# Key-value state product as eight 32-row products into the diagonal blocks, and the state updated from PSUM without a mask

### What does this kernel compute?

```python
qk = jnp.einsum('hsd,htd->hst', qh, kh) / np.sqrt(DH)     # DH = 32
C = qk * D_mat
normalizer = jnp.maximum(jnp.abs(C.sum(axis=-1, keepdims=True)), jnp.exp(-max_log_D))
h = jnp.einsum('hst,htd->hsd', C / (normalizer + EPS), vh)
```

### Which lines change?

The key-value product of four heads, one product of 128 output rows by 132 columns, becomes four products of 32 output rows by 33 columns, each written into its head's diagonal block in PSUM. The rest of the region is set to zero once, ahead of the slots, by a VectorE memset for which TensorE waits. So the mask, its three constants and the masked copy `Ut` go, and the state update reads PSUM directly. The factor `SCALE` moves into the column weights that the keys' partner is multiplied by.

```diff
         def b_s_pe(pe, t):
...
                 for g in range(2):
-                    mm = nc.tensor.matmul(bank[:, 4 + g, UO:UO + HG * DV], kw[u % 2][:, g * P:(g + 1) * P],
-                                          vv(u)[:, g * HG * DV:(g + 1) * HG * DV], start=True, stop=True)
+                    for j in range(HG):
+                        hd = g * HG + j
+                        mm = nc.tensor.matmul(bank[DH * j:DH * (j + 1), 4 + g, UO + DV * j:UO + DV * (j + 1)],
+                                              kw[u % 2][:, DH * hd:DH * (hd + 1)], vv(u)[:, DV * hd:DV * (hd + 1)],
+                                              start=True, stop=True)
             mm.then_inc(b_s, 1)
...
                 ub = bank[:, 4:6, UO:UO + HG * DV]
-                mask = blkm[:, :].unsqueeze(1).to_broadcast([P, 2, HG * DV])
+                ge(dve, b_h, t)
                 if c == 0:
-                    ge(dve, b_h, t)
-                    V.scalar_tensor_tensor(St[0][:, :, :], ub, SCALE, mask, ALU.mult, ALU.mult).then_inc(b_st, 1)
+                    V.tensor_copy(St[0][:, :, :], ub).then_inc(b_st, 1)
                 else:
-                    V.scalar_tensor_tensor(Ut[:, :, :], ub, SCALE, mask, ALU.mult, ALU.mult).then_inc(b_ut, 1)
                     if t == 1:
                         ge(dve, s_dec, 16 * HG)
-                    ge(dve, b_ut, b * 2 + c)
-                    ge(dve, b_h, t)
                     for g in range(2):
                         ins = V.scalar_tensor_tensor(St[c % 2][:, g, :], St[1 - c % 2][:, g, :], dec[:, b, g, c:c + 1],
-                                                     Ut[:, g, :], ALU.mult, ALU.add)
+                                                     ub[:, g, :], ALU.mult, ALU.add)
                     ins.then_inc(b_st, 1)
...
+            V.memset(bank[:, 4:6, UO:UO + HG * DV], 0.0).then_inc(b_uz, 1)
...
+            pe.wait_ge(b_uz, 1)
             b_s_pe(pe, 0)
...
-                    nc.scalar.copy(dst, src).then_inc(g_cols, 1)
+                    nc.scalar.activation(dst, src, ACT.Copy, scale=SCALE).then_inc(g_cols, 1)
```

More of the change, by code:

```diff
@@ L78, in build @@
         bank = ctx.enter_context(nc.psum_tensor("bank", [P, 8, 512], F32))
-        rowj = sb("rowj", [P, P]); rowjb = sb("rowjb", [P, P], BF16); pairj = sb("pairj", [P, HALF]); pcol = sb("pcol", [P, 1]); blk = sb("blk", [P, HG * DV])
+        rowj = sb("rowj", [P, P]); rowjb = sb("rowjb", [P, P], BF16); pairj = sb("pairj", [P, HALF]); pcol = sb("pcol", [P, 1]);
         tokp1 = sb("tokp1", [P, NT])
@@ L85, in build @@
         maskb = sb("maskb", [P, P], BF16); sel12 = sb("sel12", [12, HG])
-        selt = sb("selt", [12, HG]); blkm = sb("blkm", [P, HG * DV]); blkt = sb("blkt", [P, HG * DV])
+        selt = sb("selt", [12, HG]);
         eps_c = sb("eps_c", [P, 1]); neps_c = sb("neps_c", [P, 1]); revj = sb("revj", [P, NE]); one_c = sb("one_c", [P, 1])
@@ L113, in build @@
         kw = [attn(f"kw{w}", [P, D]) for w in range(2)]; St = [attn(f"St{w}", [P, 2, HG * DV]) for w in range(2)]
-        Ut = attn("Ut", [P, 2, HG * DV])
         n1 = attn("n1", [P, NH]); n2 = attn("n2", [P, NH]); n3 = attn("n3", [P, NH])
@@ L162, in build @@
         b_dl = sem("b_dl"); b_s = sem("b_s"); b_D = sem("b_D"); b_C = sem("b_C")
-        b_kw = sem("b_kw"); b_ut = sem("b_ut"); b_st = sem("b_st")
+        b_kw = sem("b_kw"); b_uz = sem("b_uz"); b_st = sem("b_st")
         b_h = sem("b_h"); b_n = sem("b_n"); b_ho = sem("b_ho")
@@ L199, in consts_pool @@
                            allow_small_or_imprecise_dtypes=True).then_inc(s_iota, 1)
-            nc.gpsimd.iota(blk[:, :].rearrange("p (h e) -> p h e", e=DV), [[DH, HG], [0, DV]], base=0,
-                           channel_multiplier=0, allow_small_or_imprecise_dtypes=True).then_inc(s_iota, 1)
             nc.gpsimd.iota(tokp1[:, :], [[P, NT]], base=1, channel_multiplier=1,
@@ L209, in consts_pool @@
                 nc.gpsimd.memset(asb[w][:, :, :], 1.0).then_inc(s_mz, 1)
-        NCONST = 16
+        NCONST = 13
         def consts_dve(dve):
@@ L217, in consts_dve @@
             nc.vector.memset(onesb[:, :], 1.0).then_inc(s_const, 1)
-            dve.wait_ge(s_iota, 5)
+            dve.wait_ge(s_iota, 4)
             nc.vector.tensor_copy(rowjb[:, :], rowj[:, :]).then_inc(s_const, 1)
@@ L223, in consts_dve @@
             nc.vector.tensor_scalar(maskb[:, :], rowj[:, :], pcol[:, 0:1], NEG, ALU.is_lt, ALU.mult).then_inc(s_const, 1)
[L224 to L227, removed]
+            dve.wait_ge(s_const, 9)
             nc.vector.tensor_tensor(selt[:, :], identf[0:12, 0:4], identf[0:12, 4:8], ALU.add).then_inc(s_const, 1)
-            dve.wait_ge(s_const, 13)
+            dve.wait_ge(s_const, 10)
             nc.vector.tensor_tensor(sel12[:, :], selt[:, :], identf[0:12, 8:12], ALU.add).then_inc(s_const, 1)
```

### What does the profiler show before the change?

How to read it: one execution, slowest core, us unless ns; L and a number is a source line. 1 busy time by engine, 2 the same in 40 slices (tenths; PEclk the granted TensorE clock), 3 DMA queues, 4 the chain that set the end, 5 groups by cost and what they waited for, 6 DMA issues and landing times.

```text
span 788.5 us, 17816 instructions
## 1 busy us (share of the span) xinstructions
PE 678.9 (86%) x6018; PEld 545.5 (69%) x6018; DVE 527.2 (67%) x1389; ACT 386.1 (49%) x973; POOL 404.8 (51%) x402
## 2 busy tenths in 40 slices
PE   1983889998899874068999999999999999999993
PEld 1541556665566663047998989988989899889893
DVE  8716899899998877964555565555555555655551
ACT  3533677777777763154344444343444443434441
POOL 5024499897989991021244453453444535444423
PEclk9995655557655655569999999999999999999997
DMA  9813789986998861173597897897988977969752
GB/s 283 270 37 122 198 267 263 297 280 208 298 300 254 269 209 54 29 307 108 166 289 238 265 281 253 232 315 213 281 259 245 291 253 234 315 200 305 231 147 49
DMA packets 85817, 179.70 MB, mean 228 GB/s; under 512 B 14881, under 2 KB 48546, under 8 KB 85730
## 3 DMA queue, kind: packets, MB, share of 16 engines
q1 hardware_dynamic: 63202, 140.10, 56.2%
q0 software_dynamic: 13824, 18.43, 10.8%
q10 hardware_dynamic: 8704, 20.06, 6.5%
HBM read 140.93 MB, written 38.67 MB: 228 GB/s over the span
## 4 chain that ended last, share of the span: by engine, by line
PE 57%; POOL 20%; issue 9%; DVE 9%; ACT 2%; DMA 2%; SPq 1%; POOLq 0%; DVEq 0%; ACTq 0%
PE bank L1096 49%; POOL whl L483 8%; POOL x L717 3%; POOL x L720 3%; POOL vp L561 3%; POOL qE L577 2%; PE bank L304 2%; PE bank L1090 2%; PE bank L307 2%; POOL kw L569 2%; DVE R L991 1%; PE bank L317 1%; DMA EB<-e_d 1%; DVE Qe L988 1%; PE bank L734 1%
## 5 line engine op out<-in xcount | busy, mean ns | idle before, releaser
L1096 PE MATMUL bank<-xh,w 128*128 128x256 bf16 (+1 forms) x1760 | 268.2, 263 | 9.7 <-DVE xl L1152 5.7
L1078 POOL DMA_INDIRECT out<-res,TS x72 | 115.4, 1603 | 214.9 <-DVE res L1213 130.9
L1096 PE MATMUL bank<-xl,w 128*128 128x256 bf16 (+1 forms) x880 | 222.5, 263 | 0.0
L1169 ACT ACTIVATE sg<-bank 128x256 f32<-128x256 f32 (+1 forms) x240 | 86.8, 362 | 230.3 <-PE bank L1096 226.6
L1096 PEld LDWEIGHTS bank<-xh,w 128*128 128x128 bf16 x1760 | 165.5, 98 | 28.5 <-issue 11.9
L1199 DVE TENSOR_TENSOR hf<-sg,bank 128x256 f32<-128x256 f32 (+1 forms) x200 | 78.9, 394 | 122.5 <-ACT sg L1169 117.4
L1096 PE MATMUL bank<-w,hh 128*128 128x256 bf16 x864 | 140.0, 273 | 0.0
L483 POOL TENSOR_TENSOR whl<-wst,whl 128x408 bf16<-128x408 f32 x96 | 94.0, 1006 | 61.2 <-ACT whl L468 61.1
L1069 POOL DMA_INDIRECT xg<-y_d,TG x72 | 72.7, 1010 | 79.0 <-DVE TS L1026 48.4
L1096 PE MATMUL bank<-w,hlo 128*128 128x256 bf16 x360 | 98.1, 273 | 0.0
L1163 ACT CAST hh<-hf 128x256 bf16<-128x256 f32 (+1 forms) x240 | 90.4, 377 | 12.9 <-DVE hf L1201 11.6
(11 more groups left out here) (222 smaller groups left out, 1107.4 us busy)
## 6 DMA issues: line engine op xcount, KB each, us to landing
w<-w_d SPq DMA_DIRECT2D x40, 1408.0 KB
w<-w_d SPq DMA_DIRECT2D x40, 768.0 KB
wst<-in_wts SPq DMA_DIRECT2D x32, 612.0 KB, 4.7
w_d<-whl ACTq DMA_DIRECT2D x32, 612.0 KB, 6.7
vb<-in_kv SPq DMA_DIRECT2D x8, 528.0 KB, 5.4
xa<-in_x SPq DMA_DIRECT2D x8, 512.0 KB, 8.5
kT<-in_kv SPq DMA_DIRECT2D x8, 512.0 KB, 8.9
xc<-in_x SPq DMA_DIRECT2D x8, 512.0 KB, 7.7
```

The costliest lines, as they stand in the source:

```text
L1078: nc.gpsimd.indirect_dma_start(out, bass.IndirectOffsetOnAxis(ap=TS[:, c0:c0 + 1], axis=0), res[w][:, j, :], None, bounds_check=TOK - 1, o ...
L1096: mm = nc.tensor.matmul(dst, l, r, start=(n == 0), stop=(n == len(pairs) - 1))
L1169: nc.scalar.activation(sg[m % 2][0:K, 0:N], bank[0:K, 2 + (NM * w + m) % 4, 0:N], ACT.Silu).then_inc(f_sg, 1)
```

### How fast was the old version?

| | |
|---|---|
| Median of 3 runs | 788.55 us (786.97 to 788.75) |
| Profiled execution, its own time | 790.31 us |
| Span of its trace | 788.5 us |
| Busy share of the span: PE, DVE, ACT, POOL | 86%, 67%, 49%, 51% |
| L499, the key-value product | 96 records, 80.1 to 284.2 us |
| L609 (masked product, 16 times), L615 (state update, 32 times) | 86.6 to 286.0 us |

### What was expected?

TensorE was taken to bound slots at half clock, VectorE's order at higher clock until GpSimd limits. About 2 us from TensorE plus 3.5 from VectorE made 5.5 us less: 783 us, range 772 to 792.

### What happened to the run time?

The kernel now needs 1.1% less time.

The changed kernel takes 779.28 us (14 runs, 776.75 to 786.0) against 788.57 us before (14 runs): 9.3 us less, a ratio of 0.989 with a 95% interval of 0.9873 to 0.9907. The forecast was 783 us, 5.5 us less.

A forecast was written before the change was run, and what follows sets the result against it.

The forecast's parts named there:

- Which engine sets the pace: In the slots: TensorE, busy 27.93 of 28 us, at half clock; VectorE's own order at a higher clock.
- TensorE's term: Key-value product: 1.25 us becomes about 1.1; 0.15 us counts only at half clock, about 2 us over 12 products.
- the equal-columns estimate: Key-value product: eight new products load 256 weight columns and stream 264, as many as before, so about 1.1 us.
- the exception: Key-value product: the eight products could overlap, as the scores do; then the group is nearer 0.5 us.
- VectorE's term: 16 slots: masked copy's 0.42 us goes, two updates fall from 0.63 to 0.29 us each; 1.1 us a slot.
- GpSimd as the next limit: In the slots not at half clock: GpSimd, busy 22.7 to 25.0 of 28 us, cuts VectorE's 8.8 us to 3.5.
- 17.6 us of VectorE time: VectorE's whole saving in the 16 slots of second and third chunks, at 1.1 us a slot.
- The feared way to slower: Key-value product: weight loads do not shrink with columns; group 2.0 us instead of 1.25, near 800 us; slower 0.18.

### Why was the prediction right in direction and range and 3.8 us short?

**The main cause.** The slots got shorter, because the change relieved both limits that they had. A lap is the time from one chunk's normalisation on VectorE to that of the chunk four later. Before, the two limits lay within 0.6 us of each other: TensorE at half clock (a lap of 27.85 us, TensorE busy 27.79) and, at a higher clock, VectorE and GpSimd together (27.31 us, neither of them full alone). TensorE's eight small products now overlap and take 0.38 us instead of 1.04, and VectorE does 1.0 us less in a slot with a state update. A full lap is now 26.45 us at either clock, set by GpSimd, busy for 26.14 of it. Over the slots that is 10.1 us of the traced span. TensorE's part alone, with the masked copy kept, took 785.67 us, 3.0 less than before. VectorE's part alone, with the full-size products kept, took 784.65 us, 4.0 less. A further 1.0 us came from the set-up. These add up to 8.0 of the 9.3 us; the rest lies within the intervals of the two runs, or comes from the two parts together. The forecast 5.5 us was 2 for TensorE and 3.5 for VectorE: of the 3.8 us that it missed, 1.0 is TensorE's part, 0.5 VectorE's, 1.0 the set-up, and 1.3 is not divided.

**Which engine sets the pace: right.** The prediction said that TensorE sets it at half clock and VectorE's own order at a higher one. With VectorE's part alone, a lap at a clock of 0.69 fell to 26.45 us and the laps at 0.50 took 27.19 to 27.74 us with TensorE busy throughout. It put too much on VectorE alone: with a third of GpSimd's weight split left out, the kernel before took 784.19 us, 4.5 less, so GpSimd had a share in the pace already, in part through VectorE, whose split of the scores fell from 979 to 789 ns beside it.

**TensorE's term: mis-sized, and near the mark by luck.** The prediction took the eight products at about 1.1 us, because they load and stream as many columns as the two they replace, and named 0.5 us as the case in which they overlap. Measured from the group's start to the next product, two took 1.04 us and eight take 0.38 us, a saving of 0.66 us, not 0.15. (The 1.25 us that it set against 1.1 is the modelled busy time, which runs past the start of the next product.) With all eight written to the same 32 output rows, the group took 1.02 us: the equal-columns estimate is right for products in a row, and the overlap of the four row groups is the difference. The Trainium skill, in "TensorEngine Tiling (Array Packing)", section "Key Properties", says that different tiles can load weights and multiply in parallel; the two group times agree, with a factor of 2.7. The prediction had the hint in front of it: the scores, eight products on 32 rows each, streamed 1024 columns in about the time in which the two full products streamed 264. It left this as the exception when it was the rule. It also took half of the slots to run at half clock. From 130 to 280 us of the trace before the granted clock averages 0.58, which between the levels 0.5 and 1 is about 0.84 of the time at half clock. With both put right the term would be 24 x 0.84 x 0.66 = 13 us (an estimate), which VectorE and GpSimd, nearly full themselves, cut to the 3.0 us that this part brought alone. That it lies close to the forecast 2 us is luck.

**VectorE's term: right in size.** Forecast 1.1 us a slot, measured 1.0: the masked copy of 0.42 us is gone and each update fell from 628 to 344 ns (forecast 290). The update had two SBUF operands and took 351 to 1045 ns while GpSimd worked; with one operand in PSUM it takes 340 to 352 ns in every slot. The Trainium skill, in "SBUF — State Buffer", section "Who interferes with whom", says that a VectorE instruction with two SBUF inputs contends with a GpSimd instruction that reads SBUF, and that one with at most one SBUF input, outside VectorE's two-port modes, does not; the spread of this line before and after agrees. The forecast kept 3.5 us of it; alone it brought 4.0. The 3.5 was chosen and not worked out, so that closeness is partly luck too.

**GpSimd as the next limit: right.** The prediction cut VectorE's gain at GpSimd's busy time. That limit, and TensorE in the laps at half clock, are why 17.6 us of VectorE time became 4.0 when VectorE's part was made alone: its lap at 0.69 stopped at 26.45 us with GpSimd busy for 26.14. In the changed kernel GpSimd runs almost without a gap:

```profile
144.19 0.72 POOL L576 TENSOR_TENSOR qE<-qT,EB 128x256 f32<-128x256 f32 x1
144.87 0.68 POOL L560 TENSOR_TENSOR vp<-vb,vp 128x264 bf16<-128x264 f32 x1
145.51 0.72 POOL L712 TENSOR_TENSOR x<-x,lsg 128x256 f32<-128x256 f32 x1
146.31 1.06 POOL L715 TENSOR_TENSOR x<-x,xc 128x256 f32<-128x256 f32 x1
147.34 3.24 POOL L479 TENSOR_TENSOR whl<-wst,whl 128x408 bf16<-128x408 f32 x3
150.53 0.62 POOL L568 TENSOR_TENSOR kw<-vb,col 128x256 f32<-128x256 f32 x1
```

These are GpSimd's instructions in the changed kernel: start, us, instruction; each starts within 0.1 us of the end of the one before. With a third of the weight split left out of the changed kernel, it took 770.88 us, a further 8.4 us. Part of VectorE's saving also went back: its split of the scores, two SBUF operands beside a GpSimd that now hardly pauses, rose from 979 to 1112 ns, and fell to 861 ns when that third was left out; GpSimd's addition of the residual rose from 892 to 1041 ns.

**What it left out.** The three mask constants were called part of the change but not priced. They stood ahead of the count for which TensorE waits before its first product, which starts at 11.63 us before and 10.34 us after. In the traces of the four kernels that keep the constants VectorE's first gate operation starts at 58.70 to 59.92 us, in the three without them at 58.13 to 58.61, so about 1.0 us of it is still there when the gates begin.

**The feared way to slower.** It was that weight loads do not shrink with their columns, so that the group would take 2.0 us; 24 groups at 0.75 us more are 18 us, so about 806 us rather than the 800 that it named. With all eight written to the same 32 rows, and so with no overlap between row groups, the group took 1.02 us.

**What stays open.** How much of TensorE's part is left once VectorE's part is in: 0.8 us with all eight products written to the same 32 rows (780.05 us), 4.4 us with the two full products kept (784.65 us, less 1.0 us of constants). The granted clocks of those runs differ, 0.835 to 0.855 and 0.819 to 0.849, and the runs at lower clocks mostly took longer, which fits a group that costs more there; no run held the clock fixed, so it stays open how much of the difference that explains.

### What carries over to other kernels?

Where several engines are each within about a tenth of a lap, price a change on every one of them and take the laps at low and at high clock apart; a gain on one engine ends at the next one's busy time, here 26.14 of 26.45 us on GpSimd. A block-diagonal result can be made by products that write only the blocks: on this shape eight products with outputs in four row groups cost 0.38 us where two full ones cost 1.04, and the mask and its pass go as well. An operand moved from SBUF to PSUM can be worth more than its element count says, where GpSimd works beside VectorE: on average 628 to 344 ns here, while the fastest of the updates with both operands in SBUF took 351.

### What did the runs show of the hardware that was not expected?

The records of single products do not show whether they overlap. One record of the eight products has a median of 246 ns with outputs in four row groups and 243 ns with all in one, while the group takes 0.38 and 1.02 us. Here the cost shows only from the start of the group to the start of what follows it.
